# Gathering source rows by blocks of the edge list, and source terms added inside the score reduction

## What was changed

Source rows are gathered by block, 196 lists instead of 220, in layer 0 and in the one-head aggregation; the windows that share a block read the same rows. The lists of source rows by block, and for each window its count of blocks and its slot, are built on VectorE at the start of the linear attention of layer 0. In the one-head aggregation the blocks land in a ring of 37, VectorE loads slot and count of a window into registers, waits until that many blocks have landed, and writes the scaled rows to a buffer of their own. In the layer-0 scores SyncE stores the source terms to a tile in on-chip memory by block, and ScalarE copies those of a window as a 34th column into the products that VectorE reduces; up to window `joined` this is done in the reduction, and for the later windows ScalarE copies them to `deferred`, added at the end. The aggregation of layer 0 loads the count of each window into a register of SyncE to find its stored rows.

```diff
-EARLY = {H1: 56, 1: 58}
+EARLY = {H1: 56, 1: 52}
+STAGED_BLOCKS = [b for b in range(NB) if b % 10 in (2, 5, 8)]
+RING = 37
+AT_SLOT, AT_COUNT = 32, 64
...
+            pool.iota(index, [[1, W]], base=0, channel_multiplier=0, allow_small_or_imprecise_dtypes=True).then_inc(s_index, 1)
+            pool.wait_ge(s_listed, 1)
...
-                                            bass.IndirectOffsetOnAxis(ap=K.src_col[:, g * GS + k:g * GS + k + 1], axis=0)).then_inc(s_gath[q], 16)
+                                            bass.IndirectOffsetOnAxis(ap=K.src_block[:, g * GS + k:g * GS + k + 1], axis=0)).then_inc(s_gath[q], 16)
...
+            pe.wait_ge(s_cast, 1)
+            for c in range(2):
+                for k in range(SUB):
+                    ins = pe.transpose(ps_m[:, 0, (c * SUB + k) * HB:(c * SUB + k + 1) * HB], block_f[:, c, k * P:(k + 1) * P], K.ident[0:HB, 0:HB])
+            ins.then_inc(s_cols, 1)
...
+            dve.wait_ge(s_block, 16)
+            dve.tensor_copy(block_f, block_i.bitcast(I32)).then_inc(s_cast, 1)
+            dve.wait_ge(s_cols, 1)
+            dve.tensor_copy(K.src_block[:, :].rearrange("e (c p k) -> e c p k", c=2, k=SUB),
+                            ps_m[:, 0, 0:NB * SUB].rearrange("e (c k p) -> e c p k", c=2, k=SUB)).then_inc(s_listed, 1)
+            dve.wait_ge(s_index, 1)
+            far = slice(0, P)
+            step(dve.tensor_copy(ahead[far], K.window[far, :]))
+            step(dve.tensor_tensor(index[far], index[far], ahead[far], ALU.subtract))
+            dve.tensor_scalar(K.window[AT_COUNT:AT_COUNT + 32, :], index[AT_COUNT:AT_COUNT + 32], 1.0, None, ALU.add)
+            step(dve.tensor_scalar(laps[far], index[far], float(RING), None, ALU.is_ge))
+            for lap in range(2, (NB - 1) // RING + 1):
+                step(dve.scalar_tensor_tensor(laps[far], index[far], float(lap * RING), laps[far], ALU.is_ge, ALU.add))
+            step(dve.scalar_tensor_tensor(K.window[AT_SLOT:AT_SLOT + 32, :], laps[AT_SLOT:AT_SLOT + 32], -float(RING), index[AT_SLOT:AT_SLOT + 32], ALU.mult, ALU.add))
...
+        at = (1 + NB) * SUB * H
+        of_block = flat[:, 0:at].rearrange("p (b n) -> p b n", b=1 + NB)
+        enc = flat[:, at:at + U2 * SUB * ROW0].rearrange("p (u n) -> p u n", u=U2)
+        at += U2 * SUB * ROW0
+        wide = SUB * H * (DH0 + 2)
+        prod = flat[:, at:at + U2 * wide].rearrange("p (u k r) -> p u k r", u=U2, r=DH0 + 2)
...
         def due(g):
-            return max(0, g) * late // groups
+            return min(late, max(0, g) * late // (groups - 9))
+
+        def known_by(g):
+            return G * (EARLY0 + due(g - 1) - BEHIND)
+
+        at += U2 * wide
+        joined = next(w for w in range(0, W, G) if w + G > known_by(w // G))
+        deferred = flat[:, at:at + (W - joined) * SUB * H].rearrange("p (w n) -> p w n", n=SUB * H)
...
             def keep(n):
                 g, q = EARLY0 + n, n % QR
                 sp.wait_ge(s_gath[q], gathered[q] + 16 * GS * (n // QR + 1))
-                sp.dma_start(K.edge_h0[g * GS * P:(g + 1) * GS * P, :].rearrange("(k p) r -> p k r", p=P),
+                sp.dma_start(of_block[:, 1 + g * G:1 + (g + 1) * G, :].rearrange("p b n -> p (b n)").rearrange("p (k h) -> p k h", h=H),
+                             rows[:, q, :, ROW0:ROW0 + H]).then_inc(s_kept[q], 16)
+                sp.dma_start(K.edge_h0[EB + g * GS * P:EB + (g + 1) * GS * P, :].rearrange("(k p) r -> p k r", p=P),
                              rows[:, q, :, 0:ROW0]).then_inc(s_kept[q], 16)
-
+                if n >= BEHIND:
+                    known(n - BEHIND)
+
+            def known(n):
+                sp.wait_ge(s_kept[n % QR], 32 * (n // QR + 1))
+                sp.sem_inc(s_known, G)
...
-                    pool.wait_ge(s_copied, n - QR + 1)
-                    pool.wait_ge(s_kept[q], 16 * (n // QR))
+                    pool.wait_ge(s_kept[q], 32 * (n // QR))
...
-            def sources(n):
-                g, q = EARLY0 + n, n % QR
-                act.wait_ge(s_gath[q], gathered[q] + 16 * GS * (n // QR + 1))
-                act.activation(al2[:, g * GS:(g + 1) * GS, :], rows[:, q, :, ROW0:ROW0 + H], ACT.Copy).then_inc(s_copied, 1)
-
+                    act.wait_ge(s_red, w + 1)
+                    act.activation(prod[:, m, :, DH0 + 1], terms_of(w) if w < joined else of_block[:, 0, :], ACT.Copy).then_inc(s_src, 1)
+
+            def terms_of(w):
+                count = act.value_load(K.window[AT_COUNT:AT_COUNT + 1, w:w + 1], min_val=1, max_val=NB)
+                act.wait_ge(s_known, count)
+                return of_block[:, count, :]
+
+            here = SUB * H
+            for home in homes:
+                end = here + home.shape[1]
+                act.activation(flat[:, here:end], home, ACT.Copy).then_inc(s_home, 1)
+                here = end
+            act.wait_ge(s_home, 1 + len(homes))
+            w = joined
             for g in range(groups):
                 encode(g // Q, g % Q)
-                for n in range(due(g - LATE), due(g - LATE + 1)):
-                    sources(n)
-            for n in range(due(groups - LATE), late):
-                sources(n)
+                while w < W and joined <= w < known_by(g) and w < G * g:
+                    act.activation(deferred[:, w - joined, :], terms_of(w), ACT.Copy).then_inc(s_late, 1)
+                    w += 1
+            for w in range(w, W):
+                act.activation(deferred[:, w - joined, :], terms_of(w), ACT.Copy).then_inc(s_late, 1)
...
-                dve.tensor_tensor(prod[:, m, :].rearrange("p (s d) -> p s d", s=SUB), enc[:, m, :].rearrange("p (s d) -> p s d", s=SUB),
-                                  ps_hd[:, m, :, 0:ROW0], ALU.mult).then_inc(s_prod, 1)
+                dve.tensor_tensor(prod[:, m, :, 0:DH0 + 1].rearrange("p (s h) r -> p s h r", s=SUB), enc[:, m, :].rearrange("p (s h r) -> p s h r", s=SUB, h=H),
+                                  ps_hd[:, m, :, 0:ROW0].rearrange("p s (h r) -> p s h r", h=H), ALU.mult).then_inc(s_prod, 1)
                 dve.wait_ge(s_prod, w + 1 + U2)
-                dve.tensor_reduce(al[:, bass.ds(w * SUB, SUB), :], prod[:, m, :].rearrange("p (s h r) -> p s h r", s=SUB, h=H),
+                dve.wait_ge(s_src, w + 1)
+                dve.tensor_reduce(al[:, bass.ds(w * SUB, SUB), :].rearrange("p s h -> p (s h)"), prod[:, m, :, :],
                                   AX, ALU.add).then_inc(s_red, 1)
...
-            dve.wait_ge(s_copied, late)
             dve.wait_ge(s_red, W + U2)
-            here = 0
-            for part in terms:
-                dve.tensor_tensor(al[:, here:here + part.shape[1], :], al[:, here:here + part.shape[1], :], part, ALU.add)
-                here += part.shape[1]
-            dve.tensor_tensor(al[:, here:, :], al[:, here:, :], al2[:, here:, :], ALU.add).then_inc(s_fin, 1)
+            dve.wait_ge(s_late, W - joined)
+            tail = al[:, joined * SUB:, :].rearrange("p (w s) h -> p w (s h)", s=SUB)
+            dve.tensor_tensor(tail, tail, deferred, ALU.add).then_inc(s_fin, 1)
...
+def aggregate_blocks(prog, K, table, kept, acc, extra):
+    RW, X = D + 1, extra.shape[2]
+    QM, QH, U2, QS, LEAD, AHEAD, J = 5, 5, 4, 4, 6, 3, J1
+    with Stage(prog, "sum_h1") as st:
+        al = K.al[:, 0:WS].rearrange("p (s h) -> p s h", h=1)
+        home = NT * acc.shape[2]
+        home += home % 2
+        ring = K.wide[:, home:home + RING * SUB * RW].rearrange("p (q s r) -> p q s r", q=RING, s=SUB)
+        at = WSP * 3
+        message_rows = K.al[:, at:at + QM * SUB * (RW + X)].rearrange("p (q s r) -> p q s r", q=QM, s=SUB)
...
+        direct = [b for b in range(NB) if b not in STAGED_BLOCKS]
+        landed = {}
+        for n, b in enumerate(direct):
+            landed[b] = (s_gath[n % QG], gathered[n % QG] + 16 * SUB * (n // QG + 1))
+        for n, b in enumerate(STAGED_BLOCKS):
+            landed[b] = (s_rows[n % QS], 16 * (n // QS + 1))
+        def free_after(b):
+            return b - RING + NT
+        block = st.block()
+        @block.sync
+        def _(sp):
+            n = 0
+            for b in range(NB):
+                while n < len(STAGED_BLOCKS) and STAGED_BLOCKS[n] <= b + LEAD:
+                    at = STAGED_BLOCKS[n]
+                    if at >= RING:
+                        sp.wait_ge(s_ready, free_after(at))
+                    sp.dma_start(ring[:, at % RING, :, :], kept[n * EB:(n + 1) * EB, :].rearrange("(s p) r -> p s r", p=P)).then_inc(s_rows[n % QS], 16)
+                    n += 1
+                sp.wait_ge(*landed[b])
+                sp.sem_inc(s_block, 1)
+        @block.gpsimd
+        def _(pool):
+            st.clear_stale(pool)
+            for n, b in enumerate(direct):
+                if b >= RING:
+                    pool.wait_ge(s_ready, free_after(b))
+                if n >= QG:
+                    pool.wait_ge(s_gath[n % QG], gathered[n % QG] + 16 * SUB * (n // QG))
+                for k in range(SUB):
```

(144 more changed lines are left out.)

15 lines of the change are left out of this document (6 added, 9 removed).

## The program it belongs to

```python
# layer 0, 8 heads of 32
alpha = einsum('ehd,hd->eh', h_src, a_src) + einsum('ehd,hd->eh', h_dst, a_dst)
enc = relu(edge_attr @ edge_W.T + edge_b).reshape(-1, H, D)
alpha = leaky_relu(alpha + sum(enc * h_dst, axis=-1))
attn = softmax of alpha over the edges of one destination
out = segment_sum(h_src * attn[..., None], dst)
# layer 1, gat_conv, first with 4 heads of 128, then with 1 head of 256
e = leaky_relu(a_src[src] + a_dst[dst])
alpha = softmax of e over the edges of one destination
out = segment_sum(h[src] * alpha[:, :, None], dst)
```

## The kernel as it stood

| what | value |
|---|---|
| time, median of 3 runs | 3664.51 us (3646.89 to 3671.11) |
| the profiled execution's own time | 3650.29 us |
| its span | 3648.8 us |
| TensorE busy | 2337.9 us (64%) |
| VectorE busy | 2048.5 us (56%) |
| GpSimd busy | 1735.5 us (48%) |
| ScalarE busy | 1237.0 us (34%) |
| one-head aggregation, 2840 to 3310 us | TensorE 297.29, VectorE 237.58, ScalarE 261.91, GpSimd 306.40 us busy, DMA 46% |
| layer-0 scores, 268 to 770 us | TensorE 315.19, VectorE 281.12, ScalarE 120.01, GpSimd 283.56 us busy, DMA 66% |

### Its profile

How to read it: one execution, slowest core, us unless ns; L and a number is a source line. 1 busy time by engine, 2 the same in 40 slices (tenths; PEclk the granted TensorE clock), 3 DMA queues, 4 the chain that set the end, 5 groups by cost and what they waited for, 6 DMA issues and landing times. The chain is left out here.

```text
span 3648.8 us, 49670 instructions
## 1 busy us (share of the span) xinstructions
PE 2337.9 (64%) x10992; PEld 1566.5 (43%) x10993; DVE 2048.5 (56%) x3849; ACT 1237.0 (34%) x3616; POOL 1735.5 (48%) x1802
## 2 busy tenths in 40 slices
PE   3625666656899379857663888886126466665394
PEld 2212233224555346534552777765014344444252
DVE  6664556558878443351775777775138454556222
ACT  3221222223776212142003666654000455563010
POOL 1675555550555201133537777754730666661313
PEclk9756666677999589977676989998556677776555
DMA  4666666663887278636976878866863444440344
GB/s 149 193 178 180 197 198 194 200 191 131 227 219 208 73 248 270 229 100 224 395 265 209 245 235 251 246 202 165 238 177 86 135 127 126 128 129 23 106 151 132
DMA packets 456711, 673.21 MB, mean 185 GB/s; under 512 B 67154, under 2 KB 333836, under 8 KB 456001
## 3 DMA queue, kind: packets, MB, share of 16 engines
q1 hardware_dynamic: 334017, 357.96, 32.3%
q0 software_dynamic: 87248, 263.43, 24.7%
q10 hardware_dynamic: 35296, 50.06, 3.8%
HBM read 494.85 MB, written 177.80 MB: 184 GB/s over the span
## 5 line engine op out<-in xcount | busy, mean ns | idle before, releaser
L1532 POOL DMA_INDIRECT xn<-table,src_col x572 | 619.0, 1082 | 256.5 <-issue 156.6
L1573 PE MATMUL sum_h_ps<-xn,sum_h_hot 128*128 128x261 f32 (+1 forms) x1936 | 563.3, 443 | 247.6 <-DVE xn L1587 111.6
L1573 PEld LDWEIGHTS sum_h_ps<-xn,sum_h_hot 128*128 128x128 f32 x1936 | 408.4, 219 | 394.0 <-issue 179.6
L1092 POOL DMA_INDIRECT arena_a<-table,src_col x264 | 263.9, 999 | 404.1 <-issue 328.3
L978 POOL DMA_INDIRECT arena_b<-table,src_col x336 | 317.6, 945 | 254.5 <-ACT xn L1015 157.5
L1596 DVE TENSOR_TENSOR arena_a<-arena_a,sum_h_ps 128x522 f32 (+1 forms) x440 | 246.4, 560 | 311.6 <-issue 130.0
L1009 ACT ACTIVATE xn<-score_ps_en 128x512 f32<-128x512 f32 x220 | 131.4, 597 | 441.7 <-remote 176.6
L999 PE MATMUL score_ps_hd<-arena_a,score_hot 128*128 x1320 | 276.4, 369 | 0.0
L1587 DVE TENSOR_TENSOR xn<-xn,al 128x514 f32<-128x514 f32 (+1 forms) x352 | 242.5, 689 | 48.6 <-issue 26.1
L1037 DVE TENSOR_TENSOR xn<-xn,score_ps_hd 128x528 f32<-128x528 f32 x220 | 154.0, 700 | 205.4 <-remote 180.4
L995 PE MATMUL score_ps_en<-enc_rows,score_attr 30*128 30x256 bf16 x440 | 115.7, 356 | 237.2 <-DVE xn L1037 177.1
(11 more groups left out here) (516 smaller groups left out, 4754.5 us busy)
## 6 DMA issues: line engine op xcount, KB each, us to landing
xn<-edge_h SPq DMA_DIRECT2D x220, 264.0 KB, 3.1
edge_h<-arena_b SPq DMA_DIRECT2D x84, 528.0 KB
arena_b<-kept SPq DMA_DIRECT2D x66, 516.0 KB
xn_t<-edge_rows SPq DMA_DIRECT2D x110, 256.0 KB, 4.6
score_h_hot<-hots SPq DMA_DIRECT2D x220, 128.0 KB
kept<-arena_a ACTq DMA_DIRECT2D x40, 516.0 KB
xn<-kept SPq DMA_DIRECT2D x66, 257.0 KB
arena_a<-in_f_w SPq DMA_DIRECT2D x16, 1024.0 KB, 8.6
```

Source lines behind the costliest of these rows:

```text
L1092: pool.indirect_dma_start(rows[:, q, s, :], None, table, bass.IndirectOffsetOnAxis(ap=K.src_col[:, w * SUB + s:w * SUB + s + 1], axis=0)). ...
L1532: pool.indirect_dma_start(rows[w][:, s, 0:RW], None, table, bass.IndirectOffsetOnAxis(ap=K.src_col[:, w * SUB + s:w * SUB + s + 1], axis=0 ...
L1573: ins = pe.matmul(ps[:, u, b, 0:part], lhsT=hot[:, w % QH, s, :], rhs=rows[w][:, s, b * part:(b + 1) * part], start=(s == 0), stop=(s == S ...
```

## Measured

The edit cost 9.3% of the run time.

The kernel after took 3995.8 us (median of 10 runs, 3983.88 to 4009.3), the kernel before 3655.37 us beside it (10 runs): a ratio of 1.0929, 95% interval 1.0899 to 1.0959. It is slower by 340 us. The profiled execution has a span of 3990.9 us, 342 us more than before.

| stretch | before | after | more |
|---|---|---|---|
| layer-0 scores, VectorE's one-hots | 271.6 to 836.3 | 275.6 to 892.6 | 52 us |
| from there to ScalarE's first one-hot of the layer-0 aggregation | 80 us | 93 us | 13 us |
| layer-0 aggregation, its matmuls | 919.8 to 1186.8 | 989.3 to 1277.1 | 21 us |
| one-head aggregation, ScalarE's one-hots | 2843.5 to 3303.3 (460 us) | 2921.0 to 3636.8 (716 us) | 256 us |

A forecast was written before the change was run, and what follows sets the result against it. It took GpSimd to pace the one-head aggregation, with TensorE's matmuls and halts leaving about 400 of 470 us. A 70 us gain less about 6 for lists and a few for loads gave -60: 3605 us, 3555 to 3655 in 8 of 10.

The forecast's parts named there:

- the sum of -60 us: Whole kernel: 70 us gained in the one-head aggregation, about 6 us lost to block lists, a few more to register loads.
- a side case: Unhidden register loads and waits, ScalarE's scores and VectorE's aggregation: half a microsecond each over 220 windows, near 3710 us; over 1% slower 0.08.
- GpSimd sets its pace: One-head aggregation, about 470 us: 308 gathers every 1.25 us take GpSimd 385 us, plus about 70 us of slot waits.
- the slot waits: GpSimd in the one-head aggregation: about 70 us, 37.4 "remote" and 31.6 on TensorE; most should go.
- 34 gathers fewer and a longer ring: One-head aggregation: 274 gathers remain, saving about 43 us of GpSimd; the ring of 37 blocks removes most slot waits.
- about 20 halts: TensorE in the one-head aggregation halts some 5 us each, 100 us; with 297 us of matmuls about 400 us.
- nothing and a few microseconds: Layer 0: no gain in the scores despite 288 gathers instead of 336; queue register loads cost a few us.
- Building the block lists: Ahead of the early gathers: costs about 6 us.

## Afterwards

### Why the prediction was wrong

It forecast 3605 us, 60 faster, with 3655 as the upper end. The kernel after took 3995.8, 340 more than before. **The main cause is VectorE's register work in the one-head aggregation:** for every window it loads the slot and the count into registers, waits on the count's value and uses the slot as an address. With both loads and that wait taken out (a fixed slot, a wait on the window's own number, so that the rows are not always the right ones) the kernel took 3739.48 us, 256 less; with the whole one-head pass put back as before it took 3745.41.

- **The step that failed is the price of VectorE's register work: the sum of -60 us holds nothing for it.** It came up only as a side case, at "half a microsecond each", ending near 3710, with a chance of 0.08 for any loss over 1%. The mechanism of that case is what happened, and its price for a load was near what unused loads cost (0.59 us). But 3710 is 3605 plus a single half microsecond for each of 220 windows; the two on VectorE that the same sentence names make 220 us, 3825. And the price per window was too low: from message to message (the multiplication that scales a window's rows) VectorE takes 1.14 us without the two loads and 3.07 with them: 1.15 more for the count and the wait on it, 0.84 for the slot and its address. 220 rounds of 3.07 us are 675 of the 716 us that the stage's one-hots span. The profile doesn't count register instructions as busy, so the work appears only as idle time "issue" (334.5 us before the message). Asked for by source line, the trace does show them on VectorE's queue (count; shortest, median and longest in ns; first and last start). The kernel after loads slot, count and tile number:

```profile
L1776 DVEq TENSOR_LOAD <-window x219: 305/314/708, 2925.3 to 3645.7; - x110
L1777 DVEq TENSOR_LOAD <-window x219: 14/521/700, 2926.1 to 3646.3; - x110
L1784 DVEq TENSOR_LOAD <-window x220: 6/524/700, 2930.6 to 3649.2; - x110
```

- The kernel before loads the tile number alone, and checks it:

```profile
L1592 DVEq TENSOR_LOAD <-window x220: 2/303/726, 2851.0 to 3307.0; - x110
L1592 DVEq SEQ_ASSERT  x220: 2/23/726, 2851.6 to 3307.6; - x110
```

- To each such load come register operations of 0.06 and 0.19 us and the check of 0.02, so that one takes the queue about 0.7 us, or 0.9 where the load itself takes 0.52. The wait on the count shows no cost of its own: from the check to the message the queue needs 0.24 us with it, and 0.34 in a run with the slot's load alone. In the kernel after, in a round without a pause, these instructions follow one another through the whole 3.07 us, with no gap over 0.1 us. The trace before could have told this: in its round of 1.15 us the queue needs 1.08 for its own instructions, beside 1.11 us of multiplication and sum. One load was hidden, and there was no room for a second.

- The Trainium skill ("Perfetto Trace Analysis", sections "Sequencer Loop" and "DVE / Act Engine Instruction") says that a sequencer pushes an engine's tensor instruction into a wait queue and goes on, while a control instruction is executed by the sequencer, in its microcode. That agrees with the traces: the one load of 0.30 us before the sum ran beside the message of 0.69 us, and two unused loads added to the kernel before lengthened its round from 1.15 to 2.33 us.

- **"GpSimd sets its pace" was wrong.** The prediction took 308 gathers, 1.25 us apart (the row that it names gives 0.99 busy and 0.26 idle in the mean, not 0.95 and 0.30; the sum is the same), plus the slot waits as the limit of the stage, and put 70 us on 34 gathers fewer and a longer ring. With 274 gathers and neither load the stage's one-hots span 473 us, before 460; GpSimd then stood idle for 147 us. So its waits for slots were not what held the stage. The gathers by block were not tried with everything else unchanged: that kernel also keeps the separate buffer for messages and a ring of 20.

- **The pauses were seen, but not all of TensorE's idle time was counted.** The prediction took about 20 halts and 100 us and added them to 297 us of matmuls, which made 400. TensorE's idle times over 2 us were 33 with 115 us before, and 33 with 136 us in the kernel with neither load; with the shorter ones it was idle for 160 us between the first and last matmul of the stage before, and for 179 there. The trace before had 179.9 us, the wait for the first message included, and the forecast names nothing that would have ended 80 of them. In these pauses VectorE's queue is slow as well: of 1231 short register instructions (0.02 to 0.19 us as a rule; the check of the loaded value is one) 129 took over 0.6 us in that stage before, 90 us in all; 132 with neither load, 28 in the kernel after. Why they do stays open.

- **TensorE's clock is a consequence.** In the one-head stage after, the granted clock was 0.50 to 0.51 in every 120 us, the lower of its two levels, 1.2 GHz, against 0.75 in the mean before; TensorE stood idle for 0.98 us before every window's matmuls, and the four took 2.10 us. With the two loads out the stage had 0.75 again and matmuls of 480 ns in the mean instead of 677. The two answers by stretch (length; busy time and count of TensorE, its weight loads, VectorE, ScalarE and GpSimd; granted clock, DMA share, GB/s), the kernel after first, then the one without those loads:

```profile
3165.00:3285.00 120.00, 80.32 (x154) 45.26 (x155) 43.55 (x78) 46.23 (x156) 49.93 (x54) 0.50 0.32 85
```

```profile
2930.00:3397.00 467.00, 287.39 (x871) 190.40 (x869) 228.98 (x436) 253.28 (x856) 264.19 (x267) 0.75 0.40 108
```

- **Layer 0 was counted as nothing and a few microseconds; it lost about 85.** Building the block lists was sized well: the scores begin 4 us later (6 were forecast). The layer-0 aggregation lost 21 us to SyncE's register load per window: that load, put into the kernel before, stretched its matmuls from 267 to 288 us. The end of the scores lost 13 us: ScalarE copies the terms of the late windows there one after the other, with a register load before each, and VectorE waits for them. The timeline of the kernel after:

```profile
900.38 0.72 DVE L1103 TENSOR_REDUCE al<-wide 128x16 f32<-128x544 f32 x1
...
901.05 0.22 ACT L1084 ACTIVATE wide<-wide 128x16 f32 x1 [0.44 <-issue]
...
917.54 1.22 DVE L1127 TENSOR_TENSOR al<-al,wide 128x1024 f32<-128x1024 f32 x1 [16.44 <-ACT wide L1084]
```

- With ScalarE's loads out (each window then takes the terms of a fixed block, not always its own), the same copies took 3.05 us together, and the stretch up to the next stage 75 us instead of 93:

```profile
894.83 3.05 ACT L1084 ACTIVATE wide<-wide 128x16 f32<-128x16 f32 x28
```

- The remaining 52 us, in the scores themselves, stay open: without ScalarE's loads they span 612 us, with the small stores alone added to the kernel before 573 (565 without). The traces say where they lie: the median window takes VectorE 1.75 us in both kernels, but TensorE is idle for 250 us in the scores instead of 202, 229 of them instead of 182 in pauses of over 2 us. All six traced kernels with the changed scores show 249 to 258 us of idle time, the three with the old ones 201 to 202. That speaks against ScalarE's copy in the chain of every window; the new order of the gathers and of SyncE's stores and waits is left, and none of these was tried alone. GpSimd now waits for SyncE's stores, where it had waited 157.5 us for ScalarE's copies. VectorE's pauses that the profile calls "remote" (assigned to no instruction) grew from 180.4 to 217.4 us over the stage, but they were 174.5 in the kernel with the one-head pass put back, whose scores take as long, so they don't account for the loss. The waits of the kernel after from 270 to 900 us:

```profile
POOL arena_b L1030 <- DMA edge_h<-arena_b: 219.8, 30, 12.0
DVE wide L1099 <- remote: 217.4, 36, 17.8
```

### What to carry to other kernels

Register loads, the operations on their values and register addresses are work of the queue, and they run one after another; count them per round as one counts busy time, by asking the trace for their source lines, and set the sum against the shortest round in the trace, not the mean one. That one load is hidden doesn't say that there is room for two. Fewer transfers help only where the issuing engine is the last to be ready: if the other engines pause together for reasons of their own, their pauses and not the transfers set the stage. Where a table drives the addresses, try first whether the order can be fixed when the program is built, or at least whether one load can serve several rounds.

### What the runs showed of the hardware

- A register load on VectorE whose value isn't used cost about 0.6 us when two stood in a row (a round of 2.33 us against 1.15). A load and a wait on its value added 1.15 us to a round, a load and its use as an address 0.84.
- The load instruction itself took 0.30 us where a round loaded the tile number alone, twice more, or with the slot. With the count in the round, its load and the tile number's load after it took 0.52 each, the slot's 0.31. What sets which wasn't tried.
- SyncE's load cost 21 us over 220 windows. On ScalarE a load stood as 0.44 us of idle time before a copy of 0.22.
- In the layer-0 scores before, TensorE paused mostly for 4 to 7 us after nearly every 64 matmuls, or after 32 and 48 (from its timeline), and VectorE and ScalarE resumed with it, though nothing in the list of waits names what released those two. The cause wasn't tried.
- With the ring wide open the gathers of the kernel with neither load ran back to back until 2975 us, and from 2938 us on VectorE stood idle for 6 to 8 us before each sum, with no releaser named; when GpSimd paused, the short rounds began. But rounds of 1.14 us stand beside gathers at the same pace from 2983 to 2989 us, so the gathers alone don't make the pauses.
